# First loads, norms of the first four tiles, router set-up and four narrowing copies in another order in an eight-core transformer block

### What is the reference?

```python
mod = (silu(c) @ wmod).reshape(4, 6, 1, -1)          # sa, ca, ga, sb, cb, gb
h = layernorm(x) * (1 + ca) + sa
def attn_ref(x):                                     # x is h here
    q, k, v = layernorm(x, ln1_w, ln1_b) @ qkv_w.T + qkv_b   # 16 heads of 64
    x = x + local_attention(q, k, v, window=128) @ proj_w.T + proj_b
    return x + gelu(layernorm(x, ln2_w, ln2_b) @ fc1_w.T + fc1_b) @ fc2_w.T + fc2_b
x = x + ga * attn_ref(h)
h = layernorm(x) * (1 + cb) + sb
logits = cosine(h, centroids) + h @ w_route.T        # 8 experts, softmax over the top 2
x = x + gb * sum_e gate_e * (gelu(h @ w1[e] + b1[e]) @ w2[e] + b2[e])
```

### What does the change do?

Four small loads go from SyncE to ScalarE's queue or later; the router weights arrive in an input already laid out by partition; the copy of the second norm's bias to bf16 moves from ahead of everything on VectorE to the start of the loop. The norm parts of tiles 0 to 3 are interleaved and come ahead of the folds of K and V, the fold of Q after them. The narrowing copies 0 to 3 are issued right after the first weights instead of in the loop at p = 6, 14, 22 and 30. The router rows and the projection's bias row become filler units in the loop.

```diff
     T_c = move("sync", cfm[:, :], c_fm[:, :], dsem["c"])
-    T_ln1 = move("sync", lnfm[:, :], ln1_fm[:, :], dsem["ln1"])
-    T_qkbin = move("sync", qkb[:, :], qkvb_fm[:, :], dsem["qkb"])
-    move("sync", ident_bf[:, :], ident_bf_in[:, :], dsem["id"])
-    T_id = move("sync", ident32[:, :], ident32_in[:, :], dsem["id"])
+    T_ln1 = move("scalar", lnfm[:, :], ln1_fm[:, :], dsem["ln1"])
+    T_qkbin = move("scalar", qkb[:, :], qkvb_fm[:, :], dsem["qkb"])
+    T_id = move("scalar", ident_bf[:, :], ident_bf_in[:, :], dsem["id"])
...
     for e_ in range(3):
         load_x(e_)
-    wr_src = bass.AP(wrouteT.tensor, 0, [[8, 128], [1024, 8], [1, 8]])
-    move("sync", v3(wr_st, 8), wr_src, dsem["cen"])
+    move("sync", wr_st[:, :], wroute_fm[:, :], dsem["cen"])
     T_cen = move("sync", cent[:, :], cent_in[:, :], dsem["cen"])
     T_ln2 = move("sync", lnfm2[:, :], ln2_fm[:, :], dsem["ln2"])
     T_fb = move("sync", fc1b_fm[:, :], fc1b_fm_in[:, :], dsem["fb"])
-    T_lnb2 = run("vector", lambda e: e.tensor_copy(lnb2_bf[:, :], lnfm2[:, 8:16]),
-                 T_ln2)
-
+    T_i32 = move("sync", ident32[:, :], ident32_in[:, :], dsem["i32"])
...
     T_b2 = move("gpsimd", b2_bf[:, :], b2_in[:, :], dsem["b2"])
+
+    for i in range(4):
+        narrow(i, dsem[f"c{i}"])
...
-    for bi, nm in enumerate(("K", "V", "Q")):
+
+    def fold_qkv(nm, bk):
...
     parts = [ln_parts(e) for e in range(4)]
+    parts[0][0]()
+    parts[0][1]()
+    parts[1][0]()
     for e in range(4):
-        for f in parts[e]:
-            f()
+        parts[e][2]()
+        parts[e][3]()
+        if e + 1 < 4:
+            parts[e + 1][1]()
+        if e == 0:
+            parts[2][0]()
+        parts[e][4]()
+        if e == 1:
+            parts[3][0]()
+        if e == 2:
+            fold_qkv("K", 4)
+        if e == 3:
+            fold_qkv("V", 5)
         ln_unit(e)()
+    fold_qkv("Q", 4)
...
-    for n in range(2):
-        T_c1 = mms(bf(4 + n)[0:1, :],
+    def c1_unit(n):
...
-    for c in range(8):
-        tk2 = run("tensor", lambda e, c=c: e.transpose(
-            bb(6)[0:128, c * 8:(c + 1) * 8], cnorm_bf[0:8, ts(c, 128)],
+    def router_unit():
...
     load_mod(0)
+    T_lnb2 = run("vector", lambda e: e.tensor_copy(lnb2_bf[:, :], lnfm2[:, 8:16]),
+                 T_ln2)
...
+        if p in (1, 3):
+            evs.append(c1_unit(p // 2))
+        if p == 0:
+            evs.append(router_unit())
         if p % 8 == 6 and p // 8 < 16:
-            narrow(p // 8, dsem[f"c{p // 8}"])
+            if p // 8 >= 4:
+                narrow(p // 8, dsem[f"c{p // 8}"])
```

More of the change, by code:

```diff
@@ L112, in build_program @@
     wmod = din("wmod", [D, 6 * D])
-    wrouteT = din("wrouteT", [D, NEXP])
+    wroute_fm = din("wroute_fm", [128, 8 * NEXP])
     cent_in = din("cent_in", [NEXP, D])
@@ L352, in build_program @@
         "ln2", "fb", *[f"c{i}" for i in range(16)], *[f"f1{i}" for i in range(6)],
-        "c", "ln1", "qkb", "id", "cen", "wm0", "wm1", "wm2", "wm3", "wK", "wV", "wQ",
+        "c", "ln1", "qkb", "id", "i32", "cen", "wm0", "wm1", "wm2", "wm3", "wK", "wV", "wQ",
         "wP", "pb", "mk", "b2", "x0", "x1", "x2", "sh0", "sh1", "sh2", "h0", "h1",
@@ L417, in build_program @@
     T_wb, T_ws = {}, {}
-    for bi, nm in enumerate(("K", "V", "Q")):
+    def fold_qkv(nm, bk):
         m0 = COL[nm] // 128
-        bk = (4, 5, 0)[bi]
         for m in range(m0, m0 + 8):
@@ L423, in build_program @@
                        [(wq3[:, k, ts(m, 128)], lnb_bf[:, k:k + 1])
-                        for k in range(8)], T_w[nm], T_lnb,
-                       T_sc if bk == 0 else None)
-        T_wb[nm] = run("vector", lambda e, m0=m0, bk=bk: e.tensor_tensor(
+                        for k in range(8)], T_w[nm], T_lnb)
+        T_wb[nm] = run("vector", lambda e: e.tensor_tensor(
             qkb[:, m0:m0 + 8], bf(bk)[:, m0:m0 + 8], qkb[:, m0:m0 + 8],
@@ L431, in build_program @@
                 qkb[:, 0:8], qkb[:, 0:8], QSCALE, None, ALU.mult), T_wb[nm])
-        if nm == "V":
-            T_vb = run("vector", lambda e: e.tensor_copy(
-                vb_bf[:, :], qkb[:, 16:24]), T_wb[nm])
         for k in range(8):
@@ L656, in proj_unit @@
                  + [(ones_bf[0:1, 0:128], c1_bf[0:1, ts(n, 512)])],
-                 fdone[i], T_aoT[e], T_wp, T_c1)
+                 fdone[i], T_aoT[e], T_wp, T_c1s["c1"])
         if n == 1:
@@ L671, in load_h @@
         T_h2l[t] = move("sync", h2[t % 2][:, :], s_h[t, :, :],
-                        dsem[f"h{t % 2}"], T_hst[t + 1], T_x1st.get(t - 2))
+                        dsem[f"h{t % 2}"], T_hst[t + 1], T_x1st.get(t - 2),
+                        T_cn, T_rw[0])
     parts = [ln_parts(e) for e in range(4)]
+    parts[0][0]()
+    parts[0][1]()
+    parts[1][0]()
     for e in range(4):
-        for f in parts[e]:
-            f()
+        parts[e][2]()
[11 more added lines that the diff above has]
+            fold_qkv("V", 5)
         ln_unit(e)()
+    fold_qkv("Q", 4)
     todo = [f for e in range(4, 8) for f in ln_parts(e)
@@ L691, in build_program, with evac @@
         f()
-    for n in range(2):
-        T_c1 = mms(bf(4 + n)[0:1, :],
[L695 to L699, removed]
+    T_c1s = {}
+    def c1_unit(n):
+        i = fcnt[0] % 2
+        fcnt[0] += 1
+        if n == 0:
+            T_c1s["vb"] = run("vector", lambda e: e.tensor_copy(
+                vb_bf[:, :], qkb[:, 16:24]), T_wb["V"])
+        tk = mms(bf(FB[i])[0:1, :],
+                 [(vb_bf[:, k:k + 1], wp3[:, k, ts(n, 512)]) for k in range(8)]
+                 + [(ones_bf[0:1, 0:1], projb_bf[0:1, ts(n, 512)])],
+                 T_c1s["vb"], T_wp, T_pb, T_ones, fdone[i])
+        def evac():
+            fdone[i] = T_c1s["c1"] = run("scalar", lambda e: e.activation(
+                c1_bf[0:1, ts(n, 512)], bf(FB[i])[0:1, :], AF.Copy), tk)
+        return evac
     rw3 = v3(rw_bf, 8)
+    T_rw = {}
     run("vector", lambda e: e.tensor_copy(rw3[:, :, 8:16], v3(wr_st, 8)), T_cen)
@@ L709, in build_program, with evac @@
         css[0:8, 0:1], css[0:8, 1:2], nhalf[0:8, :], ALU.pow), tk, T_nhalf)
-    tk = run("vector", lambda e: e.tensor_scalar(
+    T_cn = run("vector", lambda e: e.tensor_scalar(
         cnorm_bf[0:8, :], cent[0:8, :], css[0:8, 0:1], None, ALU.mult), tk)
-    for c in range(8):
-        tk2 = run("tensor", lambda e, c=c: e.transpose(
-            bb(6)[0:128, c * 8:(c + 1) * 8], cnorm_bf[0:8, ts(c, 128)],
-            ident_bf[0:8, 0:8]), tk, fdone[0], T_id)
-    fdone[0] = T_rw = run("vector", lambda e: e.tensor_copy(
-        rw3[:, :, 0:8], v3(bb(6)[:, 0:64], 8)), tk2)
+    def router_unit():
+        i = fcnt[0] % 2
+        fcnt[0] += 1
+        for c in range(8):
+            tk2 = run("tensor", lambda e, c=c: e.transpose(
+                bb(FB[i])[0:128, c * 8:(c + 1) * 8], cnorm_bf[0:8, ts(c, 128)],
+                ident_bf[0:8, 0:8]), T_cn, fdone[i], T_id)
+        def evac():
+            fdone[i] = T_rw[0] = run("vector", lambda e: e.tensor_copy(
+                rw3[:, :, 0:8], v3(bb(FB[i])[:, 0:64], 8)), tk2)
+        return evac
     T_mq, T_mld, T_mrow = {}, {}, {}
@@ L1147, in p3 @@
                            for k in range(8)], T_h2e[t], T_posd.get(t - 1),
-                          T_rw, T_b1s[7])
+                          T_rw[0], T_b1s[7])
         def p4():
@@ L1472, in build_program @@
         tk = run("tensor", lambda e, t=t: e.transpose(
-            bf(0)[0:8, 0:128], gx[0][:, ts(t, 8)], ident32[:, :]), T_gd, prev)
+            bf(0)[0:8, 0:128], gx[0][:, ts(t, 8)], ident32[:, :]), T_gd, prev,
+            T_i32)
         prev = run("scalar", lambda e, t=t: e.activation(
@@ L1559, in _stage_inputs @@
         "wmod": np.ascontiguousarray(np.asarray(inputs["L0_wmod"], f32)),
-        "wrouteT": np.ascontiguousarray(
-            np.asarray(inputs["L0_ffn_w_route"], f32).T),
+        "wroute_fm": np.ascontiguousarray(
+            np.asarray(inputs["L0_ffn_w_route"], f32).T.reshape(8, 128, 8)
+            .transpose(1, 0, 2).reshape(128, 64)),
         "cent_in": np.ascontiguousarray(
```

### Where does the old version spend its time?

The page is one execution under the profiler, slowest core; times in us unless marked ns, Lnnn a source line. Parts: engine busy times, 40 slices in busy tenths (PEclk is TensorE's granted clock), DMA queues, the critical chain, the costliest instruction groups (busy, mean ns, idle before and its releaser), DMA issues.

```text
span 1543.6 us, 24787 instructions; the slowest of 8 cores (1504.7 to 1543.6 us)
## 1 busy us (share of the span) xinstructions
PE 1184.6 (77%) x8741; PEld 697.1 (45%) x8877; DVE 685.8 (44%) x1355; ACT 490.4 (32%) x1106; POOL 264.4 (17%) x364
## 2 busy tenths in 40 slices
PE   0317898848377887777998898999999705999996
PEld 0113444424234454444765565666666402343453
DVE  0266367636363566564242533525435331223332
ACT  0003455525244465422222232222332202332242
POOL 2022111100010000011012121212211120333333
PEclk9858999979698998667999999999999956999998
DMA  9953299999868567796953737558323396888865
GB/s 162 162 115 113 68 150 152 175 128 163 132 137 75 88 118 127 146 260 172 261 143 69 178 91 143 164 83 191 98 95 111 119 365 200 165 143 156 156 124 84
DMA packets 104448, 223.12 MB, mean 145 GB/s; under 512 B 14224, under 2 KB 47152, under 8 KB 100224
## 3 DMA queue, kind: packets, MB, share of 16 engines
q0 software_dynamic: 56240, 86.70, 38.7%
q1 hardware_dynamic: 28592, 107.77, 22.9%
q10 hardware_dynamic: 19488, 26.98, 9.8%
HBM read 192.64 MB, written 117.10 MB: 201 GB/s over the span
## 4 chain that ended last, share of the span: by engine, by line
PE 55%; DMA 15%; DVE 11%; issue 7%; ACT 4%; POOL 2%; another core or an unknown queue 2%; SPq 2%; ACTq 1%; POOLq 0%; DVEq 0%
PE bank L242 22%; PE pair L242 15%; PE bank L1057 11%; DMA y<-arena 5%; DMA arena<-s_x 3%; PE bank L250 3%; DMA arena<-wmod 3%; DVE arena L590 2%; DMA lnfm<-ln_fm 2%; SPq L235 2%; ACT arena L594 2%; DMA arena<-s_xsa 1%; PE pair L566 1%; PE pair L250 1%
## 5 line engine op out<-in xcount | busy, mean ns | idle before, releaser
L242 PE MATMUL bank<-arena 128*128 128x512 bf16 (+5 forms) x1648 | 369.5, 365 | 50.3 <-ACT arena L644 22.2
L242 PE MATMUL pair<-arena 128*128 128x256 bf16 (+3 forms) x2616 | 354.9, 281 | 17.6 <-DMA arena<-wqkvT 10.7
L242 PEld LDWEIGHTS pair<-arena 128*128 128x128 bf16 x2624 | 245.8, 99 | 119.3 <-issue 29.7
L1057 PE MATMUL bank<-arena 128*128 128x512 bf16 x960 | 255.6, 382 | 6.7 <-DVE arena L1076 3.1
L242 PEld LDWEIGHTS bank<-arena 128*128 128x128 bf16 (+2 forms) x1712 | 144.8, 101 | 220.3 <-issue 108.1
L1047 ACT ACTIVATE arena<-pair,fc1b_fm 128x256 bf16<-128x256 f32 x256 | 121.3, 474 | 352.9 <-PE pair L242 349.6
L594 ACT ACTIVATE arena<-pair,arena 128x384 bf16<-128x384 f32 x256 | 146.5, 578 | 173.1 <-DVE arena L590 146.1
L250 PE MATMUL bank<-ident_bf,arena 128*128 128x128 bf16 x1056 | 96.1, 239 | 76.0 <-DVE arena L468 36.3
L1401 DVE SCALAR_TENSOR_TENSOR arena<-bank,arena,repl 128x512 f32<-128x512 f32 (+1 forms) x96 | 71.9, 749 | 161.7 <-PE bank L242 161.7
L1057 PEld LDWEIGHTS bank<-arena 128*128 128x128 bf16 x1024 | 101.0, 99 | 75.4 <-issue 10.9
L250 PEld LDWEIGHTS bank<-ident_bf,arena 128*128 128x128 bf16 x1056 | 75.4, 107 | 110.8 <-issue 95.9
(11 more groups left out here) (144 smaller groups left out, 1032.7 us busy)
## 6 DMA issues: line engine op xcount, KB each, us to landing
arena<-s_w SPq DMA_DIRECT2D x32, 1024.0 KB, 22.4
arena<-x_ext SPq DMA_DIRECT2D x34, 512.0 KB, 6.2
s_w<-w_in POOLq DMA_DIRECT2D x16, 1024.0 KB, 12.9
s_xsa<-arena ACTq DMA_DIRECT2D x4, 2084.0 KB, 37.8
arena<-s_xsa ACTq DMA_DIRECT2D x32, 260.5 KB, 5.2
s_h<-arena SPq DMA_DIRECT2D x16, 512.0 KB, 4.4
arena<-wmod POOLq DMA_DIRECT2D x16, 512.0 KB, 11.1
arena<-s_h SPq DMA_DIRECT2D x16, 512.0 KB, 11.1
```

What stands on the lines that cost most here:

```text
L242: fn = (lambda e, l=l, r=r, i=i: e.matmul(out, l, r, start=(i == 0), stop=(i == n - 1)))
L1057: T_2[mu] = run("tensor", lambda e, lt=lt, n=n, b=b: e.matmul(bf(b)[:, :], tT[mu % 4][:, ts(lt, 128)], wf2[:, m, ts(n, 512)], start=(m == ...
```

### What were the times without the change?

| what | value |
|---|---|
| time, median of 3 runs | 1535.41 us (1529.23 to 1543.14) |
| the profiled execution, its own time | 1545.17 us |
| its span on the slowest core (core 4) | 1543.6 us |
| spans of the eight cores | 1504.7 to 1543.6 us |
| busy TensorE / VectorE / ScalarE / GpSimd | 77% / 44% / 32% / 17% |

### What was expected?

The prediction took the head as bound by a delayed row on SyncE's queue, then by weights, and the loop by full DMA engines. 1535 less 41 (head), 4 (filler) and 20 (copies) gave 1470 us, range 1442 to 1506.

### Faster or slower?

Faster: a run takes 3.7% less time than it did.

| what | before | after |
|---|---|---|
| time, median | 1539.28 us (4 runs, 1529.23 to 1553.87) | 1480.95 us (4 runs, 1472.95 to 1591.66) |
| ratio after / before, 95% interval | | 0.9625 (0.9539 to 0.9711): faster |
| profiled execution: its time, span on its slowest core | 1545.17, 1543.6 us (core 4) | 1482.26, 1480.7 us (core 5) |

The ratio leaves out two slow executions: 1553.87 us before and 1591.66 us after, in the latter of which a whole die ran at a lower granted clock.

The account below looks back on a forecast made before the run.

Parts of the forecast that it names:

- The change takes the delayed row out of that chain.: Before the first full-width product: the row landing at 54.65 us, delayed on SyncE's queue, stops holding up VectorE; weights then bound.
- The head, 41 us.: Up to the first full-width product: first full-width unit near 84 us instead of 125.2, saving 41 us.
- The router rows and the bias row as filler, 4 us.: Gap near 170 us, ahead of the loop: router and bias row moved out as filler, saving about 4 us more.
- The copies, 20 of 42 us.: Loop: four narrowings leave a stretch with full DMA engines, saving 20 of TensorE's 42.2 us of waits for modulation weights.
- Giving the head back to a loop bound by its transfers, 1532 us.: Loop, counter-case: started 41 us earlier it meets the same bytes and waits longer, ending at about 1532 us; no separate chance.
- GpSimd held while it queues four more transfers.: Head, risk allowed for: GpSimd held while queueing the four copies, as SyncE was, delaying the norms by up to 20 us.

### Why was the prediction near, and which of its steps missed?

The kernel went from 1539 to 1481 us, a ratio of 0.9625; 1470 us had been forecast, with 1442 to 1506 as range. Direction and both places of the gain were right: the head, which is all that comes before the first full-width product, and the loop over pairs of heads. Two terms were too large, the third came near for reasons other than those given, and the part given to one cause belongs mostly to another; that the sum was near is in part luck.

The main cause is the order of work on VectorE in the head. Before, VectorE had to fold the K, V and Q weights before it could touch a norm, and the folds of V and Q waited for their weights, Q's until 81.4 us; the norms of four tiles then took another 35 us, with TensorE all but idle. With the norms and folds reordered alone the kernel took 1509.7 against 1536.5 us (ratio 0.984), and the first full-width product was evacuated (copied out by ScalarE) at 107.6 instead of 128.6 us, the median of the cores. Of these 21 us I put some 6 to the interleaving of the norms, by the timelines, and the rest to the folds' place; no run separates them. With the first loads reordered as well it was 89.8 us and the ratio 0.975. The smaller second cause is the place of four narrowing copies: with these alone issued ahead of the loop the ratio was 0.988.

**"The change takes the delayed row out of that chain."** The prediction told the head as a chain over SyncE's queue, held for 21.6 us, and a late bias row that lands at 54.65 us at the front of VectorE's stream, and let the change free that chain. This is the step that failed. With the first loads alone reordered, so that SyncE was not held, the late row was out of VectorE's way and the modulation products were done near 42 instead of 66 us, the kernel was no faster: ratio 0.9985 with an interval of 0.9956 to 1.0015. VectorE then merely waited 46.7 us for K's fold, and its first norm began at 82.8 us against 86.9 before; these few us go with Q's weights, which came at a median of 76.8 instead of 81.5 us. The row that carried the answer stood in the profile before: TensorE's product for Q's fold was released by its weights at 81.38, and VectorE's stream had Q's fold ahead of the norms. Of two waits in one stream the earlier one costs nothing while the later ends at a fixed time. Only once the norms no longer stand behind Q's fold does the late row bound the head, and then it is worth 18 us there (107.6 to 89.8). The forecast of the whole change did not suffer from this, as the change has both edits.

**The head, 41 us.** It gave 37.0 (first evacuation 128.6 to 91.6). Two bounds had been put at the same time, the norms with two folds from 48 to 83 us, and Q's weights at 81.4. The first was pessimistic: the modulation rows stood at 43, and the last norm pass came at 75.8. This did not matter, as the other bound was the one that held: Q's weights came at a median of 86.2 us, and the first evacuation followed 5.4 us later. That they came later is not the copies' doing: with everything changed but the copies it was 86.9, with the copies alone moved 81.5 as before, and with only order and loads changed 84.3. In the kernels where they are later, x tiles are read and norms stored while the weights still come in; that these transfers delay the weights is likely, but no run shows it.

**The router rows and the bias row as filler, 4 us.** They gave nothing that can be seen. From the first evacuation to the first modulation unit, the first of the small products in the loop that make the later modulation rows, it is 75.1 us in the kernel before, 75.1 with order and loads changed alone, and 74.6 with the filler added to these: the gap ahead of the loop is 5 us shorter, the start of the loop 5 us longer. The wait that made the gap did not go away: TensorE waited 3.9 us for the centroids from VectorE without the filler and 3.0 us with it, and the bias row's products, of two times 1.89 + 0.37 us, brought a new wait of 1.7 us for a copy on VectorE. In the first 23 us of the loop TensorE was busy for at least 22.4 us on every core without the filler, so there these products are work like any other. The two ratios, 0.9753 without the filler and 0.9727 with it, don't differ beyond their intervals.

**The copies, 20 of 42 us.** The net was close to that (1.0% to 1.2%, 15 to 19 us) and the reasons were not. The 42.2 us were those of one core, the slowest; the median core waited 24.1 us for modulation weights. The forecast had that half of the waits would stay; they went away entirely on every core with the copies alone moved, and on six of eight in the whole change. The other two wait 11.4 and 14.6 us for the weights of the first modulation unit, whose load (issued at 136.0, used at 179.9 us on one of them) GpSimd issues behind the copies. The forecast had no term for this and for a second cost: the copies now drain while the x tiles of the second group are loaded, and VectorE waits 4.0 to 9.3 us a core for these. In the whole change the first modulation unit comes 77 to 81 us after the first evacuation on six cores and 87 and 91 us on the two that wait for weights, against 74 to 77 us without the moved copies; all the same the loop ends 17.8 us earlier (624.7 against 642.5). On one core with 9.3 us, the longest, TensorE stood 2.7 and 3.8 us for VectorE in that stretch, against 0 and 1.7 us without the moved copies. With the copies alone moved VectorE waited as long for x, and that stretch grew by only 0.6 us. On the mechanism, the Trainium skill, page Trainium Kernel Development and Optimization, section Key Constraints, says that transfers issued from SyncE, ScalarE and GpSimd run on the same 16 DMA engines and interleave. The traces agree: the waits for the x tiles of the second group, loaded on SyncE's queue, appear only in the kernels where GpSimd issued the copies early (6.4 to 9.9 us with the copies alone, none in the kernel before, with order and loads changed, or with everything but the copies). The 3.0 to 4.5 us that VectorE waited for x with the order alone changed are for the fourth tile, near 85 us, in the head.

**Giving the head back to a loop bound by its transfers, 1532 us.** This did not happen. With everything changed but the copies, the loop took 503.1 us against 500.4 before, some 5 us of it the filler's, and the waits for modulation weights were 16.6 against 24.1 us; with only order and loads changed, on another chip, it was 492.9 and 21.2 us. A DMA share of 1.1 in the loop was read as "full", and is, but the loop is paced by TensorE; only the few transfers that TensorE needs at once cost time when they stand behind others.

**GpSimd held while it queues four more transfers.** It was not: the four copies were issued from 9.79 to 13.1 us, and GpSimd's first arithmetic came at 13.18, long before the modulation rows at 43.

Not settled: why the waits for modulation weights in the loop were 16.6 us with everything but the copies changed, and not the 24.1 of before (the spread over the cores of one run, 6.7 to 25.7 us, is larger than that); and why that kernel's loop is 10 us longer than the one with only order and loads changed, of which the filler's products explain half and the other chip may explain more.

### What carries over to other kernels?

On an engine that works in order, list the waits of its stream with the time at which each ends: while the last one ends at a fixed time, taking away an earlier one gives nothing (here 0.15%, inside the noise). Once the order was changed, the same edit gave 18 us in the head. Work that needs no weights goes ahead of work that waits for them. Transfers that nobody needs soon are best put where the DMA engines are idle, even at the price of a small delay to the loads there; and filler only gains where the engine that it lands on has time to spare and its inputs are ready.

### What did the runs show of the hardware?

SyncE was held 21.6 us on the issue of a small load (20.9 us in the kernels with the order alone and the copies alone changed) right behind the load of 8 numbers at a time for the router; with the same numbers laid out by partition, and three other small loads off SyncE's queue, that issue took 0.45 to 1.43 us. Which of the two edits freed it was not tested, and what held it, the trace doesn't say; it ended at 27 us, while the first weights were still landing.

A load on one engine's queue passed weights that another had queued earlier: after the change SyncE issued an x tile at 52.11, it had landed when VectorE used it at 60.90, and Q's weights, issued by GpSimd before 7.4, landed at 84.67. The Trainium skill, page DMA: Bandwidth & Descriptors, section Queues, rings and completion order, says that each DMA engine takes turns between the queues that have work for it; by that rule, this is what one sees. GpSimd's own weights landed in the order of their issue, 12 to 13 us apart (52.06, 64.54 and 77.36 with the first loads alone changed).

TensorE's granted clock was 0.50 in 80 to 120 us of the kernel before, its lower level of 1.2 GHz, after a stretch with few products, and the first full-width products ran at a mean of 0.76. After the change the clock still starts low under the first full-width units, 0.71 in 80 to 100 us, and is 1.00 in 100 to 120.
